# A gated-linear-attention layer with a feed-forward net on one core: the diagonal's two-column matmuls issued between the 512-column matmuls of the next token group

## The diff under test

The diagonal's function goes. Token group 1 and the diagonal are one function, in which the first two-column product comes after the first 512-column matmul, two after the second, then one, one, two and one. The semaphore of the token group is raised by its last 512-column matmul, that of the diagonal by the very last product. Both waits now stand ahead of the first matmul.

```diff
-            def diag(t):
+            def token_group_and_diag(t, j):
+                pe.wait_ge(g_out, g_vg(t, j) - 2)
                 pe.wait_ge(qk_ready, t + 1)
-                for g in range(G):
-                    last = nc.tensor.matmul(ps[:, bank_x, 2 * g:2 * g + 2], qk[:, g, :], select,
-                                            start=True, stop=True)
-                last.then_inc(diag_done, 1)
...
+                after = (0, 1, 3, 4, 5, 7, 8)
+                for i, (x_part, w_part) in enumerate(products):
+                    wide = nc.tensor.matmul(dst, x_part, w_part, start=i == 0, stop=i == len(products) - 1)
+                    for g in range(after[i], after[i + 1]):
+                        last = nc.tensor.matmul(ps[:, bank_x, 2 * g:2 * g + 2], qk[:, g, :], select,
+                                                start=True, stop=True)
+                    if i == len(products) - 1:
+                        wide.then_inc(g_done, 1)
+                        last.then_inc(diag_done, 1)
...
                 level(t, 0, first)
-                diag(t)
-                token_group(t, 1)
+                token_group_and_diag(t, 1)
                 level(t, 1)
```

More of the change, by code:

```diff
@@ L435, in level @@
                     last.then_inc(lev_done, 1)
-            def diag(t):
+            def token_group_and_diag(t, j):
+                pe.wait_ge(g_out, g_vg(t, j) - 2)
                 pe.wait_ge(qk_ready, t + 1)
-                for g in range(G):
-                    last = nc.tensor.matmul(ps[:, bank_x, 2 * g:2 * g + 2], qk[:, g, :], select,
-                                            start=True, stop=True)
-                last.then_inc(diag_done, 1)
+                b = j % B
+                dst = ps[:, bank_g[(7 + j) % 3], :]
+                products = []
+                for c in range(KC):
+                    x_h, x_l = x_hi[:, c, b * C:(b + 1) * C], x_lo[:, c, b * C:(b + 1) * C]
+                    w_h, w_l = wa_hi[:, c, 2 * D:2 * D + DV], wa_lo[:, c, 2 * D:2 * D + DV]
+                    products += [(x_h, w_h), (x_h, w_l), (x_l, w_h)]
+                after = (0, 1, 3, 4, 5, 7, 8)
[7 more added lines that the diff above has]
+                        last.then_inc(diag_done, 1)
             def transpose_o(t, b):
```

## The program it belongs to

```python
q = (x @ Wq) * scale; k = x @ Wk; v = x @ Wv          # 4 heads, key width 64, value width 128
g = log_sigmoid(x @ gk_w1 @ gk_w2 + gk_b) / 16.0
def step(S, inp):                                     # scan over the tokens of one head
    qt, kt, vt, gt = inp
    S = exp(gt)[:, None] * S + kt[:, None] * vt[None, :]
    return (S, qt @ S)
o = scan(step, S0, (q, k, v, g))
o = o * rsqrt(mean(o * o, -1) + EPS) * rms_w
x = layernorm(x + (o * silu(x @ Wg)) @ Wo)
# then a gated three-layer net with ternary weights, and a second layernorm
```

## Baseline

| | |
|---|---|
| median of 3 runs | 1199.4 us (1194.02 to 1199.82) |
| span of the profiled execution | 1195.4 us |
| TensorE matmul busy | 1128.3 us (94%) |
| VectorE busy | 752.7 us (63%) |
| chain that ended last | TensorE 70%, VectorE 18%, issue 6%, ScalarE 4% |
| line 441 on that chain | 1% |

### Its profile

The page is one execution under the profiler, slowest core; times in us unless marked ns, Lnnn a source line. Parts: engine busy times, 40 slices in busy tenths (PEclk is TensorE's granted clock), DMA queues, the critical chain, the costliest instruction groups (busy, mean ns, idle before and its releaser), DMA issues.

```text
span 1195.4 us, 17447 instructions
## 1 busy us (share of the span) xinstructions
PE 1128.3 (94%) x6016; PEld 963.6 (81%) x6016; DVE 752.7 (63%) x1312; ACT 450.1 (38%) x726; POOL 273.6 (23%) x335
## 2 busy tenths in 40 slices
PE   7989899898989899859999999999999999999997
PEld 4878797887878787747888888888888888888886
DVE  7788888888889888836345264373463552633634
ACT  3262636354544536324124143251151331422411
POOL 4735364545545463520000000000000000000000
PEclk9989989898989898979999999999999999999999
DMA  7084202020101101241000000000000000000000
GB/s 271 14 306 152 68 0 83 0 62 22 54 30 39 45 30 36 58 195 72 1 1 18 1 1 18 0 15 2 0 18 0 0 18 0 0 18 0 18 1 19
DMA packets 16846, 50.24 MB, mean 42 GB/s; under 512 B 1568, under 2 KB 10288, under 8 KB 16048
## 3 DMA queue, kind: packets, MB, share of 16 engines
q1 hardware_dynamic: 16816, 49.83, 12.0%
HBM read 45.63 MB, written 15.73 MB: 51 GB/s over the span
## 4 chain that ended last, share of the span: by engine, by line
PE 70%; DVE 18%; issue 6%; ACT 4%; POOL 0%; DVEq 0%; DMA 0%; ACTq 0%; SPq 0%; POOLq 0%
PE ps L596 48%; PE ps L383 8%; PE ps L433 6%; PE ps L674 4%; DVE att L953 3%; DVE q L917 2%; DVE state L1035 2%; DVE x_lo L909 1%; PE ps L441 1%; DVE q L932 1%; DVE x L1004 1%; DVE small L1021 1%; DVE x_hi L907 1%; ACT gl L698 1%; ACT ex L724 1%
## 5 line engine op out<-in xcount | busy, mean ns | idle before, releaser
L857 ACT ACTIVATE hf<-ps,scales 128x512 f32<-128x512 f32 x128 | 88.3, 690 | 342.4 <-PE ps L596 342.3
L596 PE MATMUL ps<-ha_hi,wh1r 128*128 128x512 f32 x512 | 200.1, 391 | 0.0
L596 PE MATMUL ps<-ha_lo,wh1r 128*128 128x512 f32 x512 | 199.3, 389 | 0.0
L596 PE MATMUL ps<-hb_lo,wh2r 128*128 128x512 f32 x512 | 199.2, 389 | 0.0
L596 PE MATMUL ps<-hb_hi,wh2r 128*128 128x512 f32 x512 | 199.2, 389 | 0.0
L433 PE MATMUL ps<-q,k 128*128 128x128 f32 x896 | 128.0, 297 | 30.6 <-DVE q L917 22.1
L433 PEld LDWEIGHTS ps<-q,k 128*128 128x128 f32 x896 | 121.4, 210 | 42.7 <-DVE q L917 24.4
L1157 DVE CAST ha_hi<-hf 128x512 fp32r<-128x512 f32 x64 | 27.3, 427 | 158.3 <-ACT hf L857 158.3
L1307 POOL COPY xcur<-x 128x1024 f32 (+1 forms) x7 | 7.3, 1042 | 513.7 <-DVE x L1004 513.7
L596 PEld LDWEIGHTS ps<-ha_hi,wh1r 128*128 128x128 f32 x512 | 96.1, 188 | 22.7 <-issue 2.0
L596 PEld LDWEIGHTS ps<-hb_lo,wh2r 128*128 128x128 f32 x512 | 96.1, 188 | 19.9
(11 more groups left out here) (139 smaller groups left out, 2219.5 us busy)
## 6 DMA issues: line engine op xcount, KB each, us to landing
stage<-dw SPq DMA_DIRECT2D x32, 352.0 KB, 3.1
dw<-in_wh SPq DMA_DIRECT2D x2, 4096.0 KB, 28.1
xs<-in_xT SPq DMA_DIRECT2D x8, 512.0 KB, 3.8
xtok<-in_x SPq DMA_DIRECT2D x8, 512.0 KB, 3.6
wh1r<-dw SPq DMA_DIRECT2D x1, 4096.0 KB, 12.5
wh2r<-dw SPq DMA_DIRECT2D x1, 4096.0 KB, 13.4
out<-x SPq DMA_DIRECT2D x7, 512.0 KB, 2.9
dw<-in_w SPq DMA_DIRECT2D x1, 3072.0 KB, 14.2
```

What stands on the lines that cost most here:

```text
L596: last = nc.tensor.matmul(dst, as_is(w[:, c, m * P:(m + 1) * P]), as_is(half[:, c, :]), start=c == 0 and half is h_hi, stop=c == n - 1 and ...
L857: nc.scalar.activation(hf[:, m % 2, :], ps[:, m % 4, :], ACT.Gelu, scale=scales[:, layer + 1, m:m + 1]).then_inc(gelu_done, 1)
```

## A guess before measuring

TensorE was taken to set the pace here by about a microsecond a tile. A third of at most 6 us from an earlier clock return, less a small loss from the later diagonal, gave net 1 us: 1198.5 us, between 1191 and 1205.

## Timing with the edit

New time over old: 1.0043, so close to no change.

The changed kernel takes 1203.68 us (median of 8 runs, 1202.12 to 1205.28) against 1198.93 us (8 runs): a ratio of 1.0043, 95% interval 1.0032 to 1.0054. It is slower by a little under half a per cent. Spans of the profiled executions: 1201.9 and 1195.4 us.

The account below looks back on a forecast made before the run.

Parts of the forecast that it names:

- TensorE's own time for the diagonal and the group stays: Diagonal and token group 1 on TensorE: no gain counted, about 6.0 us for both pieces at that tile's clock.
- the clock would come back sooner: From the diagonal into level 1: earlier wide matmuls might restore TensorE's clock two microseconds sooner, bringing level 1 that much earlier.
- a possible 6 us: Level 1's earlier start, capped by VectorE's idle time: at most some 0.9 us in each of 7 tiles; a third expected.
- The way named for a slower outcome: Diagonal done at 282.8 instead of 280.1 at low clock, its copy 1.6 us later: 0.6 to 0.85 us a tile, 1204.5 us.
- 1.03 us of idle time: VectorE's wait between finishing the diagonal's copy at 283.82 and level 1's first half; it caps the gain.

## Review

### Why the forecast of a small gain was wrong

The forecast was 1198.5 us, a gain of about 1 us: no work is removed, TensorE's time for both pieces stays, and wide matmuls issued earlier bring TensorE's clock back sooner. The measured time is 1203.68 us, 4.75 us above before, inside the forecast range of 1191 to 1205.

- **The main cause is TensorE's clock.** TensorE waits 2.67 us between the two halves of level 0, and behind that wait the granted clock falls to 0.50, the 1.2 GHz level. In four of the six loop tiles this half clock now lasts 13 to 14 us in place of 7 to 10, through level 1 and most of token group 2, and TensorE alone is then on the chain that ended last from level 0 to level 2, where VectorE's copies were before; these tiles take 64.5 to 64.8 us against 63.4 to 64.15. In the other two the clock is back early or does not fall at level 0, and falls later, in level 2 and the output projection that follows it (64.57 and 65.07 us). With the wait of level 0 and that ahead of level 2 filled with throwaway matmuls, which hold the clock at 1.00 but for short falls, the mixed order takes 1196.80 us and the old order, all products in one run, 1196.53 us, ratios 0.9979 and 0.9982 to the kernel before: no loss is left.
- **That TensorE's own time for the diagonal and the group stays was right.** The forecast put it at about 6.0 us; it is 5.97 us before and after at the 1.2 GHz level. In the mixed group a wide matmul and one product start 0.85 us apart (278.89 to 279.74); before, a wide matmul took 0.43 and a product, two instructions, 0.41. One weight load hides behind a wide matmul, and the wide matmul's own load is then exposed. The Trainium skill, in "TensorE: Matmul & The Clock Gate", Part 2 (Step-by-step), says that the next tile's weights load while this tile's matmul runs; the sums just given agree with the overlap of one load at a time.
- **The step that failed is that the clock would come back sooner, and so bring a third of a possible 6 us.** The forecast let it come back two microseconds sooner, with level 1 that much earlier. In tile 4 it came back about 13 us after the start of level 0's second half, in place of 10. Level 1 went from 2.62 to 3.41 us and token group 2 from 1.48 to 2.51. The possible 6 us was too large as well: with both waits filled the clock falls only briefly, in two or three of the six loop tiles, and the gain is 0.2%, about 2.5 us. The Trainium skill, in "TensorE: Matmul & The Clock Gate", Part 1 (What's actually happening), says that "the default state is throttled, and activity releases the throttle". The traces agree in part: the clock falls behind most waits of 2.4 to 2.7 us and returns under work, but in tile 4 TensorE was busy for 13.34 of 13.50 us while it stood at 0.50. Neither says which order of matmuls returns it soonest.
- **A sooner return was no gain either.** In tile 1 of the changed kernel the clock did not fall at level 0 at all; it fell behind a wait of 2.38 us ahead of level 2, and the tile took 64.57 us against 64.14 before. With token group 1 in one piece ahead of the products, the clock was back after 3.5 us in most tiles. The kernel took 1204.64 us all the same: TensorE was then ahead, waited 2.38 us for VectorE's copies, and the clock fell again, where TensorE sets the pace. The forecast looked at the clock only up to level 1.
- **The way named for a slower outcome had nearly the time, 1204.5 us, and the wrong cause; that the time fits is luck.** It was that the clock stays low as before and the diagonal, ready later, delays VectorE's copy by 1.6 us and eats its 1.03 us of idle time. The delay came: the copy waits 1.66 to 1.87 us in five tiles of eight. But with the copy reading a constant and not waiting, the kernel still took 1203.31 us, 1.0036 of before (1.0024 to 1.0049), against 1.0043 with the wait: VectorE waited for level 1 instead. In the old order a late release does cost: with that wait alone added, 1205.08 us or 1.0058. In the mixed order TensorE, slow through level 1 and group 2, is later still, and at most a small part of the loss is the wait's.
- **Where the clock is low decides what it costs.** In the kernel before, the 7 to 10 us of half clock lie on the diagonal and level 1, where VectorE has work of its own; its tiles take 63.4 to 64.15 us, and 63.5 to 63.7 with both waits filled. With only the wait of level 0 filled in the mixed order, the clock fell once, for three to four microseconds, in most tiles: on the diagonal's copy and level 1 in three of them, which take 63.4 to 63.9 us, and in level 2 and the projection in two, which take 65.1. A sixth tile waited the same 2.39 us ahead of level 2 with no fall behind it, and took 63.54.

What stays open is why the mixed order keeps the clock low for longer: no run varied the density of the matmuls alone with everything else the same. The order does not settle it alone: one tile with the token group in one piece ahead of the products was low for 13 to 14 us too, and one mixed tile, with the copy not waiting, for only 10, which took 63.30 us.

### What to carry to other kernels

When a stretch runs at half clock, ask first whether TensorE sets the pace in it; in one trace a fall of three to four microseconds was nearly free under VectorE's copies and cost 1.6 us a tile when it came a few microseconds later. A reorder that does not change TensorE's work can still move the low stretch onto the path, and making TensorE quicker in one place can open a wait that drops its clock in the next. Filling the waits in both orders is a direct way to tell a clock's effect from an order's. A late release on another engine is a third suspect, and taking out its wait alone tests it.

### What was not expected of the hardware

Waits of 2.38 to 2.46 us were followed by a fall to half clock in level 2, although TensorE had run at full clock for at least six microseconds before them. The length of the wait does not decide it alone: with the wait of level 0 filled, the clock fell behind a wait of 2.39 us in two tiles and stood at 1.00 behind the same wait in a third. Nor is a busy TensorE enough to bring it back: it was busy for 13.34 of 13.50 us in tile 4 of the changed kernel, at 0.50. And throwaway matmuls paid: nineteen extra wide matmuls a tile, some 4.4 us of TensorE's time (19 at the 0.23 us pitch of the full-clock groups), made the kernel 0.2% faster than before.
